# Two-layer routed FFN and attention on one core: attention's stages of a tile spread over more loop turns, bias matmuls inside the query loop, stacked combine weights, gelus moved up

### Which function is being tuned?

```
# layer 0: x = x + ffn(cond(x))
cond: softmax router over 8 experts, top 2, plus a shared expert;
      y = sum_e w_e * (leaky(x Wg_e) * (x Wu_e)) Wd_e + shared
ffn:  scores = sigmoid(x gate) + bias; 2 of 4 groups, top 4 of 16 experts, scale 2.5;
      y = sum_e w_e * (silu(x Wg_e) * (x Wu_e)) Wd_e + shared
# layer 1: x = x + moe(attn(x))
attn: q, k normed; 16 heads, one key and value head, one null key;
      sim = 8 q k + relative position bias (a small MLP with two norms and silus), causal, masked
      softmax; values; Wout; layernorm with g_out
moe:  router over 8 experts, top 2; h = norm(x) * ln_g_e + ln_b_e
      y_e = gelu(h W1_e + b1_e) W2_e + b2_e + x; out = sum_e gate_e * y_e
```

### Which lines change?

The spread of combine weights becomes one matmul: rounded rows stand in partitions 0 to 15 and the low rows in partitions 32 to 47 of one tensor, and the selector has the identity twice. Lrelu becomes Prelu with alpha 0.01; Sigmoid becomes Exp of the negative on ACT with an addition and a reciprocal on DVE; the position norms' roots become powers on POOL (`position_rstd`), and their reciprocals go. The 64 bias matmuls go out of stage 3 into the query loop, 8 records per tile (`shift_bias`), into bank 7; `scale_w1(e)` waits for tile e's share and stands, with `high_w1`, one turn later and behind `q_turned`. The query transposes use one pair of banks instead of two in turn. In attention the norms of a tile move one turn later on DVE, its rstds on POOL are parted over two turns, `project`, `out_turn` and `route` move one turn later on PE, `subtract` and `exps` stand in the turn before their sums, and the splits of W2 stand one turn earlier at the end of POOL's turn. At the end, routing of the first half stands ahead of tile 6's norm, and the gelus of steps 0 and 1 are laced singly between the copies of the last tiles. The diff, cut to its core (of ACT's last part only the new lines are shown):

```diff
@@ -493,0 +495,6 @@
+            def position_rstd(n, sig):
+                pool.wait_ge(v_rp, sig)
+                link(pool.tensor_tensor(rp_sd[:, n:n + 1], rp_mv[:, n, 1:2], eps_t[0:POSN, 0:1], ALU.add))
+                pool.tensor_tensor(rp_sd[:, n:n + 1], rp_sd[:, n:n + 1], half_neg[0:POSN, 0:1], ALU.pow)\
+                    .then_inc(pool_rp, 1)
...
@@ -496,0 +504,2 @@
+                if n == CH_F + 5:
+                    position_rstd(0, 1)
...
@@ -613 +624 @@
-                act.activation(g_sb[:, u % 2], bank(2 * (u % 2)), ACT.Lrelu).then_inc(act_g, 1)
+                act.activation(g_sb[:, u % 2], bank(2 * (u % 2)), ACT.Prelu, alpha=0.01).then_inc(act_g, 1)
...
@@ -640 +646 @@
-            act.activation(r_s[:, :, :], bank(4)[:, 0:P].rearrange("p (t e) -> p t e", e=F_EXP), ACT.Sigmoid)\
+            act.activation(r_s[:, :, :], bank(4)[:, 0:P].rearrange("p (t e) -> p t e", e=F_EXP), ACT.Exp, scale=-1.0)\
...
@@ -681 +683 @@
-                act.wait_ge(pe_b1, 1)
+                act.wait_ge(pe_b1, e + 1)
...
@@ -696 +697,0 @@
-                scale_w1(t)
...
@@ -699 +700,2 @@
-                high_w1(t)
+                    scale_w1(t - 1)
+                    high_w1(t - 1)
...
@@ -700,0 +703,2 @@
+            scale_w1(TILES - 1)
+            high_w1(TILES - 1)
...
@@ -855,2 +875 @@
-                pe.matmul(bank(4 + i % 2), gate_sel[:, q, :], gate_hi[:, cols], start=True, stop=False)
-                pe.matmul(bank(4 + i % 2), gate_sel[:, q, :], gate_lo[:, cols], start=False, stop=True)\
+                pe.matmul(bank(4 + i % 2), gate_sel[:, q, :], gate_rows_r[:, cols], start=True, stop=True)\
...
@@ -560,30 +570,31 @@
                 pool.tensor_tensor(act_lo[:, cols], act_T[:, cols], act_hi[:, cols].bitcast(f32), ALU.subtract)\
                     .then_inc(pool_xe, 1)
-            def norms(t):
+            def out_rstd(t):
                 pool.wait_ge(v_st, t + 1)
                 rstd_of(0, slice(t, t + 1))
+            def input_rstd(t):
                 pool.wait_ge(v_st2, t + 1)
                 rstd_of(0, slice(t, t + 1))
             subtract(0)
-            subtract(1)
             probs(0)
-            for t in range(TILES):
+            for t in range(TILES + 1):
+                if t + 1 < TILES:
+                    subtract(t + 1)
+                if t >= 2:
+                    input_rstd(t - 2)
                 if t + 1 < TILES:
                     probs(t + 1)
                 if t >= 1:
-                    norms(t - 1)
-                if t in (2, 3):
-                    split_w2(t - 2)
-                if t == 5:
+                    out_rstd(t - 1)
+                if t in (1, 2):
+                    split_w2(t - 1)
+                if t == 6:
                     low_half(0)
-                if t + 2 < TILES:
-                    subtract(t + 2)
-            norms(TILES - 1)
+            input_rstd(TILES - 1)
             low_half(1)
             for e in range(2, M_EXP):
                 split_w2(e)
...
@@ -746,46 +752,60 @@
+            def gelu_block(k, b):
+                act.wait_ge(pe_m_up, M_BLK * k + b + 1)
+                if k >= 2:
+                    act.wait_ge(v_glo, 2 * (k - 2) + b // 2 + 1)
+                c = e * M_BLK + b
+                act.activation(gelu[:, k % 2, b, :], bank(b), ACT.Gelu, bias=bias1[:, c:c + 1])\
+                    .then_inc(act_gelu, 1)
+            def gelu_high(k):
+            def gelus(k):
+                for b in range(M_BLK):
+                    gelu_block(k, b)
+                gelu_high(k)
+            exps(0)
+            for t in range(TILES):
+                if t + 1 < TILES:
+                    exps(t + 1)
+                att_turned(t)
+                null_turned(t)
+                if t >= 2:
+                    out_turned(t - 2)
+                if t in (1, 2):
+                    high_w2(t - 1)
+                if t == 5:
+                    high_half(0)
+                if t == 6:
+                    first_half_logits()
+            route_exp(0)
+            gelu_block(0, 0)
+            gelu_block(0, 1)
+            out_turned(TILES - 2)
+            gelu_block(0, 2)
+            gelu_block(0, 3)
+            gelu_high(0)
+            gelu_block(1, 0)
+            gelu_block(1, 1)
+            gelu_block(1, 2)
+            gelu_block(1, 3)
+            gelu_high(1)
+            route_exp(1)
+            for k in range(2, steps):
...
@@ -959,6 +978,8 @@
-            pe.wait_ge(ld["w1"], 16)
-            for i in range(M_EXP * M_BLK):
-                e = i // M_BLK
-                mm = pe.matmul(bank(2)[:, i:i + PAD], w_stage[:, i * P:(i + 1) * P],
-                               vec[:, V_LNB + e:V_LNB + e + PAD], start=True, stop=True)
-            mm.then_inc(pe_b1, 1)
+            def shift_bias(e):
+                pe.wait_ge(ld["w1"], 16)
+                pe.wait_ge(v_kv, 1)
+                for i in range(e * M_BLK, (e + 1) * M_BLK):
+                    mm = pe.matmul(bank(7)[:, i:i + PAD], w_stage[:, i * P:(i + 1) * P],
+                                   vec[:, V_LNB + e:V_LNB + e + PAD], start=True, stop=True)
+                mm.then_inc(pe_b1, 1)
...
@@ -993,4 +1014,2 @@
-                if t == 1:
-                    pe.wait_ge(v_kv, 1)
-                if t >= 2:
-                    pe.wait_ge(act_qT, t - 1)
+                if t >= 1:
+                    pe.wait_ge(act_qT, t)
...
@@ -1012,0 +1032 @@
+                shift_bias(t)
...
@@ -1104,25 +1130,26 @@
             scores(0)
             scores(1)
             for t in range(TILES):
+                values(t)
                 null_turn(t)
-                values(t)
+                if t >= 1:
+                    project(t - 1)
                 if t + 2 < TILES:
                     scores(t + 2)
-                if t == TILES - 2:
-                    pe.wait_ge(v_max, TILES - 1)
-                    m_up(0, (0, 1))
+                if t >= 3:
+                    route(t - 3)
                 if t >= 2:
-                    route(t - 2)
-                project(t)
-                if t == TILES - 1:
-                    pe.wait_ge(v_max, TILES)
-                    m_up(0, (2, 3))
-                if t >= 1:
-                    out_turn(t - 1)
+                    out_turn(t - 2)
+            pe.wait_ge(v_max, TILES)
+            m_up(0, (0, 1))
+            project(TILES - 1)
+            m_up(0, (2, 3))
+            route(TILES - 3)
+            out_turn(TILES - 2)
+            m_up(1, (0, 1))
             route(TILES - 2)
-            m_up(1)
             out_turn(TILES - 1)
+            m_up(1, (2, 3))
             pe.wait_ge(v_wo, TILES)
             turn_half_gates(0)
             pe.wait_ge(act_attT, TILES)
...
@@ -1178,2 +1204,4 @@
-            dve.tensor_copy(gate_sel[0:F_EXP, :, :].rearrange("p q (h m) -> p (q h) m", h=2),
-                            ident[0:F_EXP, 0:F_EXP].unsqueeze(2).broadcast_to([F_EXP, F_EXP, DH])).then_inc(v_sel, 1)
+            for g in (0, LOW_ROW):
+                dve.tensor_copy(gate_sel[g:g + F_EXP, :, :].rearrange("p q (h m) -> p (q h) m", h=2),
+                                ident[g:g + F_EXP, g:g + F_EXP].unsqueeze(2).broadcast_to([F_EXP, F_EXP, DH]))\
+                    .then_inc(v_sel, 1)
...
@@ -1239,2 +1267,2 @@
-                    dve.tensor_tensor(gate_lo[0:rows, cols], bank(4 + s)[0:rows, :],
-                                      gate_hi[0:rows, cols].bitcast(f32), ALU.subtract).then_inc(v_gates, 1)
+                    dve.tensor_tensor(gate_rows_r[LOW_ROW:LOW_ROW + rows, cols], bank(4 + s)[0:rows, :],
+                                      gate_rows_r[0:rows, cols].bitcast(f32), ALU.subtract).then_inc(v_gates, 1)
...
@@ -1251,3 +1279,2 @@
-            def rp_norm(n, sig):
-                dve.wait_ge(act_rp, sig)
-                link(dve.reciprocal(rp_sd[:, n:n + 1], rp_sd[:, n:n + 1]))
+            def rp_norm(n):
+                dve.wait_ge(pool_rp, n + 1)
...
@@ -1296,0 +1324,2 @@
+            link(dve.tensor_scalar(r_s[:, :, :], r_s[:, :, :], 1.0, None, ALU.add))
+            link(dve.reciprocal(r_s[:, :, :], r_s[:, :, :]))
...
@@ -1564,23 +1593,23 @@
             summed(0)
             turned_probs(0)
             for t in range(TILES):
+                if t >= 2:
+                    att_normed(t - 2)
+                    input_normed(t - 2)
                 if t + 1 < TILES:
                     summed(t + 1)
                 if t >= 1:
                     projected(t - 1)
                 if t + 1 < TILES:
                     turned_probs(t + 1)
-                if t >= 1:
-                    att_normed(t - 1)
                 if t + 2 < TILES:
                     scored(t + 2)
-                if t >= 1:
-                    input_normed(t - 1)
-                if t == TILES - 2:
-                    dve.wait_ge(act_lg, 1)
-                    route_half(0, logits0[:, :])
+            dve.wait_ge(act_lg, 1)
+            route_half(0, logits0[:, :])
```

(4 more changed lines are left out.)

78 lines of the change are left out of this document (26 added, 52 removed).

### Where does the old version spend its time?

How to read it: one execution, slowest core, us unless ns; L and a number is a source line. 1 busy time by engine, 2 the same in 40 slices (tenths; PEclk the granted TensorE clock), 3 DMA queues, 4 the chain that set the end, 5 groups by cost and what they waited for, 6 DMA issues and landing times.

```text
span 346.8 us, 5241 instructions
## 1 busy us (share of the span) xinstructions
PE 280.3 (81%) x1904; PEld 222.2 (64%) x1904; DVE 232.8 (67%) x471; ACT 158.7 (46%) x249; POOL 92.3 (27%) x139
## 2 busy tenths in 40 slices
PE   2867998899999958375478765788769999999994
PEld 2755665576999836254356554566557888888883
DVE  5568737867477297867746552664676778888885
ACT  2668244642000336576022313322693776867670
POOL 3998700001111013223224354452110111100100
PEclk9999999999999966986869989999896999999998
DMA  7961000005500000001700000000055400000002
GB/s 189 256 104 15 1 0 1 2 0 82 201 2 4 0 2 0 0 0 46 199 2 2 2 2 0 3 2 1 0 171 168 151 0 2 1 1 2 0 0 60
DMA packets 23496, 14.50 MB, mean 42 GB/s; under 512 B 10288, under 2 KB 20133, under 8 KB 23472
## 3 DMA queue, kind: packets, MB, share of 16 engines
q1 hardware_dynamic: 22608, 13.71, 14.5%
q0 software_dynamic: 864, 0.46, 1.4%
HBM read 13.55 MB, written 0.62 MB: 41 GB/s over the span
## 4 chain that ended last, share of the span: by engine, by line
PE 55%; DVE 20%; issue 8%; ACT 8%; POOL 7%; DMA 1%; SPq 1%; DVEq 0%; POOLq 0%; ACTq 0%
PE ps L796 12%; PE ps L798 11%; PE ps L797 11%; PE ps L945 5%; DVE n L1431 3%; PE ps L892 2%; POOL arena L548 2%; PE ps L962 2%; PE ps L1073 2%; PE ps L855 2%; POOL rstd L524 2%; POOL arena L539 2%; PE ps L856 1%; DVE ssum L1491 1%; PE ps L1060 1%
## 5 line engine op out<-in xcount | busy, mean ns | idle before, releaser
L796 PE MATMUL ps<-act_hi,w_hi 128*128 128x512 f32 x120 | 50.2, 418 | 11.5 <-DVE arena L1197 5.0
L771 ACT ACTIVATE att_bias<-ps,bias 128x512 f32<-128x512 f32 x64 | 43.0, 690 | 15.6 <-PE ps L798 15.5
L797 PE MATMUL ps<-act_lo,w_hi 128*128 128x512 f32 x120 | 48.1, 401 | 0.0
L798 PE MATMUL ps<-act_hi,w_lo 128*128 128x512 f32 x120 | 48.0, 400 | 0.0
L1598 DVE TENSOR_TENSOR g_lo<-att_bias,g_hi 128x1024 fp32r<-128x1024 f32 x32 | 38.9, 1225 | 1.2 <-ACT g_hi L777 0.6
L796 PEld LDWEIGHTS ps<-act_hi,w_hi 128*128 128x128 f32 x120 | 23.3, 194 | 19.0 <-issue 11.7
L998 PE MATMUL ps<-ident,arena 128*128 128x128 f32 x64 | 12.7, 363 | 17.6 <-DVE arena L1438 14.3
L798 PEld LDWEIGHTS ps<-act_hi,w_lo 128*128 128x128 f32 x120 | 23.3, 194 | 5.4
L797 PEld LDWEIGHTS ps<-act_lo,w_hi 128*128 128x128 f32 x120 | 23.4, 195 | 4.5
L1073 PE MATMUL ps<-w_out,arena 128*128 128x128 f32 x128 | 17.6, 295 | 9.4 <-DVE xc L1515 8.6
L998 PEld LDWEIGHTS ps<-ident,arena 128*128 128x128 f32 x64 | 10.2, 189 | 21.2 <-DVE arena L1438 17.8
(11 more groups left out here) (286 smaller groups left out, 668.2 us busy)
## 6 DMA issues: line engine op xcount, KB each, us to landing
arena<-gate_m SPq DMA_DIRECT2D x16, 256.0 KB, 5.3
w_stage<-in_L_ffn_W SPq DMA_DIRECT2D x1, 2048.0 KB, 10.9
w_stage<-in_L_ffn_W SPq DMA_DIRECT2D x8, 256.0 KB, 4.4
x_tok<-in_x SPq DMA_DIRECT2D x2, 256.0 KB, 3.1
w_stage<-in_L_ffn_w_gate SPq DMA_DIRECT2D x1, 512.0 KB, 4.7
w_stage<-in_L_ffn_w_up SPq DMA_DIRECT2D x1, 512.0 KB, 4.6
w_stage<-in_L_cond_Wq SPq DMA_DIRECT2D x1, 512.0 KB, 4.8
f_down<-in_L_ffn_w_down SPq DMA_DIRECT2D x1, 512.0 KB, 5.5
```

Source lines behind the costliest of these rows:

```text
L771: act.activation(gelu[:, k % 2, b, :], bank(b), ACT.Gelu, bias=bias1[:, c:c + 1])\
L796: pe.matmul(dst, wh, xh, start=first, stop=False)
L797: pe.matmul(dst, wh, xl, start=False, stop=False)
L798: return pe.matmul(dst, wl, xh, start=False, stop=last)
```

### How long did it take before?

| | us |
|---|---|
| median of 3 runs | 346.26 (346.18 to 351.01) |
| the profiled execution, its own time | 348.6 |
| its span, first to last instruction | 346.8 |
| busy in the span: PE, DVE, ACT, POOL | 280.3, 232.8, 158.7, 92.3 |
| mean granted clock of TensorE, share of full speed | 0.929 |

### What did the forecast say?

No single engine was taken as the bound; in attention the order of work was. Terms summed to -18.7 us: 348.6 profiled to 329.9, or 327.5 against the median, as the profile lay 2.3 above it; range 320 to 335.

### Did it help?

New time over old: 0.945, so faster.

The changed kernel takes **328.51 us** (median of 4 runs, 327.55 to 330.49) beside 347.17 (346.18 to 351.01) of the kernel before on the same chip: ratio 0.945, 95% interval 0.9361 to 0.954. On a second chip, with 6 runs, it was 327.08 beside 348.48, ratio 0.9398 (0.9354 to 0.9441). The forecast was 327.5, and the profiled execution took 327.55 (span 325.7), where the sum gave 329.9. Now and then an execution of any kernel here takes some 2 to 3% longer; medians and ranges count these in, ratios and their intervals leave them out.

The account below looks back on a forecast made before the run.

Parts of the forecast that it names:

- Stacked weights: First and second stage: dropping the low matmul of each spread saves 0.23 us where on the chain, -4.85 us in all.
- Tables: First stage: one table load less ahead of routing, -0.73 us; second stage: added reciprocal and addition on DVE, net +0.5.
- rival E: First stage: Prelu doesn't share Exp's table, so the -0.73 is lost and the time is 328.3 us; chance 0.06.
- first stage's -2.58: Up to the second stage's first product (f): predicted 2.58 us less, from stacked weights (1.85) and the table load (0.73).
- Bias matmuls: Query rows start earlier, -5.9 us; in the query loop one late turn and the last share cost +2.3.
- Attention: Four tiles: splits cost nothing, turns of 7.5 us including 0.7 for DVE's product held by POOL's subtraction; -7.3 us.
- End and gelus: End of attention: DVE no longer waits 3.05 us for the first half's gates; earlier routing gives some back; -2.7 us.
- The last stage: From 260 us on: PE is nearly full and nothing of the change touches it, so 0 us.
- A: Rival, attention: POOL and DVE don't exclude each other, turns of 6.8, 3 us less: 324.5 us; chance 0.13.
- B: Rival, query loop: ACT's coupling to PE costs 4 us more, by low clock or stalls: 331.5 us; chance 0.12.
- C: Rival: attention keeps its old pace, turns of 9, only the tail gains: 334 to 336 us; chance 0.08.
- D: Rival: PE stays at the low clock through attention, slower than before at 360 us; chance 0.02.

Follow-up runs that it names:

- e2: The kernel before with only Prelu for Lrelu, Exp for Sigmoid, and the position norms' roots on POOL: 346.11 us, ratio 0.9953.
- e11: The changed kernel with g_out in PSUM, the second norm behind the next tile's sum, and bias shares of 2, 1, 1, 3, 1: 322.40 us.
- e9: The kernel before, only with POOL's next subtraction issued ahead of the split of W2 in attention: 341.02 us, ratio 0.9804.
- e4: The kernel before with only attention's new order, the moved gelus and the W2 splits: 336.12 us, ratio 0.9667.
- e3: The kernel before with only the bias matmuls moved into the query loop, one share a turn: 346.47 us, ratio 0.9974.
- e12: The kernel before with only the bias matmuls in the query loop, in shares of 2, 1, 1, 3, 1 over five turns: 344.46 us, ratio 0.9862.
- e6: The changed kernel with g_out copied to PSUM, so the first norm's product has one SBUF input: 324.49 us, ratio 0.9364.
- e8: The changed kernel with the bias matmuls in shares of 2, 1, 1, 3, 1 over the first five query turns: 325.64 us, ratio 0.9381.
- e10: The changed kernel run once more, with no edit: 327.08 us, ratio 0.9398.
- e5: The changed kernel with the two W2 splits back ahead of a subtraction on POOL, ACT's copies one turn later: median 332.51 us, ratio 0.9411.
- e7: The changed kernel with the second norm of tile t - 2 behind the sum of tile t + 1 on DVE: 323.23 us, ratio 0.9297.
- e1: The kernel before with the stacked combine weights alone, one matmul a spread: 341.72 us, ratio 0.9846.

### Why was the prediction right, point by point?

- **Stacked weights, -4.85.** Right in mechanism; 5.8 alone (3.2 to 7.5 by its interval), of which 3.4 to 4.3 lie in the two stages that it touches. The second stage gave the 3.0 said, the first 0.3 to 1.2 of the 1.85: that term was sized too high.
- **Tables, -0.73, then +0.5.** Right: one load hides or doesn't by what waits behind it, and rival E is out. The reciprocal took 0.95, 1.0 had been chosen between 0.3 and 2.0, so it is partly luck that this came out. The second stage lost 0.82. The added work is 1.25 there; of the 1.02 that PE waited, 0.73 went in e2, but PE goes on 0.83 us behind the first f product in both, so that gain lies ahead of the cut.
- **The first stage's -2.58 came out as -0.89 in the pair of traces.** Part of this goes with the clock. The clock of 25 to 31 us differs between executions of the same code. Windows of the kernel before, the changed kernel, and e11, whose first stage is the changed one:

```profile
25.00:31.00 6.00, 3.50 (x15) 2.49 (x16) 4.54 (x12) 4.21 (x6) 5.99 (x11) 1.00 0.43 26
```

```profile
25.00:31.00 6.00, 5.11 (x12) 3.60 (x13) 4.05 (x12) 1.41 (x4) 5.99 (x11) 0.57 0.32 20
```

```profile
25.00:31.00 6.00, 4.50 (x24) 3.30 (x23) 4.37 (x12) 2.69 (x6) 6.00 (x11) 1.00 0.30 20
```

  With the old first stage the first f product came at 53.36 and 52.46 (clock 1.00, before and e9), at 53.47 (0.72, e4) and at 54.47 and 54.74 (0.60 and 0.63; e3, e12); with the new one at 51.38, 50.81 and 51.21 (1.00; e6, e8, e11), at 50.45 (0.72, e10) and at 52.47, 52.77 and 52.39 (0.54 to 0.58; changed, e5, e7). At like clock the gain is 1.8, 3.0 and 2.1 us. e10, which had the 3.0, needed 1.6 more for the second stage; counted to the residual addition behind both stages the gains are 4.0, 3.7 and 4.3, where the prediction had 5.1. So 0.8 to 1.4 are missing at like clock, and e1 puts them in the first stage's 1.85.
- **Bias matmuls, -5.9 and +2.3.** The first is 5.6. Of the second, the one late turn of 1.4 came as worked out. The other turns were 4.60 where I had 4.46, which I had not counted (0.6 in all), and the 0.91 behind the loop was made up by PE's clock, which I had not foreseen; e8, without that share, is 0.54 slower there. e3 shows that it could have been dearer: there the loop gave back 3.2.
- **Attention, -7.3.** It was 8.7. The exclusion was sized at 0.7 and measured at 0.66; the turn without it at 6.8 and measured at 6.56. Most of the 0.24 are overlaps of neighbours on DVE that I added up as whole durations: the transpose occupies 0.63 until the next starts, not 0.76, the second norm 0.26, not 0.34. With the 0.04 of the collision that is 0.28 a turn, and four turns take 28.9 instead of 30. What I had not seen is the share of the splits. The kernel before has turns of 7.45, 7.89 and 8.08 without a split, and the new order with its collision has 7.22; e9 shows that 6.15 of the 8.72 are the splits alone. I had named ACT's late copy, but put no price on it and told the cure as a place on POOL; e5 has the old place, an early copy, and turns no longer for it.
- **End and gelus, -2.7.** 3.2. The wait of 3.05 is gone; what the gelus did isn't shown, as no run parts the two.
- **The last stage, 0.** 1.1 less: the low clock at its start lasts a little shorter (0.98 against 0.96 of the earlier trace rows in the 80 us). This isn't the change's: with the old order of the end e2, e3 and e12 took 84.1 us for that stage, e9 85.2 and the kernel before 85.55.
- **Rivals.** A is out by e6, E by e2. B had the loop cost 4 more than the 2.3; it cost 1.0, and 3.2 in e3. C had turns of 9; they are 7.22. D needed PE at the low clock in attention; it stood at 1.00 from 185 us.

The sum of the terms was short by 2.4 us (-18.7 for -21.1). More was gained than said in attention (1.4), the query loop (1.3), the last stage (1.1), the end (0.5) and up to the sum of tile 3 (0.3); less in the first stage (1.7), the second (0.3) and ahead of the query loop (0.3). So 4.7 one way and 2.2 the other partly cancel, and part of the 21.1 is the pair of traces: the one before lay 1.4 above its median, the one after was the lowest of its four. That 18.7 met the difference of the medians on the first chip to 0.1 is luck; on the second it was 21.4.

The page "SBUF — State Buffer" of the Trainium skill (section "Who interferes with whom") has, beside the operation with two SBUF inputs, that a `tensor_scalar` may enter a mode that takes the shared ports too. e7 agrees: the second norm, SBUF to SBUF, takes 1.08 beside POOL's probabilities instead of 0.35. The first norm reads PSUM; it overlaps the subtraction's first 0.24 us, and neither is longer for it (0.40 and 1.07). No run moves the second norm's input to PSUM, so that the mode is the reason is not shown. The prediction had drawn on that section for the product alone.

### What carries over to other kernels?

Where turns of a loop differ in length, explain the long ones first: two of four turns held an off-path job whose input came late, and moving two lines was worth a third of a large rewrite (7.5 of 21.4 us on one chip). An in-order queue punishes what stands ahead with a late input, not what stands ahead. When two engines share a port, count the collisions of each new order with both operations' places, as a norm moved out of one wait can land in the next; and when a serial chain across engines bounds a turn, shorten only what lies on it.

### What did the runs show of the hardware?

- An operation of DVE held by POOL appears in the trace as a long one, not as a late start with idle time: 0.90 to 1.20 for the product beside a subtraction of 1.07, 1.08 for a norm of 0.35 beside probabilities of 1.05. A mean that has grown without a larger shape is the sign to look for.
- Prelu, Copy, Exp and the rounding copies ran with no load between them; 15 loads of 1.28 became 7, and 1.5 us came of the part that did it.
- A reciprocal of DVE on 128 columns took 0.95 and on 16 columns 0.25; the product on 128 columns took 0.29.
- In 25 to 31 us, seven executions of the same code (the changed kernel's first stage) had PE's clock at 1.00 (2.4 GHz all the time) three times, at 0.72 once and at 0.54 to 0.58 (1.2 GHz most of it) three times. PE's wait just ahead of it was 2.16 to 2.27 us in all seven, and the kernel before had 1.00 after 3.06; what sets it stays open here.
- With the same wait of 2.77 us ahead of them, 16 matmuls took 2.02, 2.51, 2.74, 3.36 or 3.75 us in different turns and executions, by the clock that PE was granted.
